# Second attention: seven of thirteen key blocks multiplied in plain f32, six split in two units

## The diff under test

The blocks multiplied in plain f32 go from 4 to 7, those split from 9 to 6. There are two split units of three blocks each instead of three; ScalarE makes the high part of the first and VectorE that of the second. The fourth unit becomes the third and has blocks 6 to 12. The places of the `pv` steps of blocks 6 to 12 in TensorE's order follow from `SPLIT`, and the copies of the values on ScalarE are three instead of four, the last of seven blocks.

```diff
--- before.py
+++ after.py
@@ -1045,8 +1045,8 @@
         for i, (kind, j) in enumerate((("kt", 0), ("qt", 0), ("kt", 1), ("kt", 2), ("kt", 3), ("qt", 1))):
             put("pe", at + 0.6 + 1.2 * i, kind, g, j)
             put("act", at + 1.6 + 1.2 * i, kind, g, j)
-    for j in range(4):
-        put("act", (4.8, 6.8, 8.8, 13.4)[j], "values", 0, j)
+    for j in range(NU):
+        put("act", (4.8, 6.8, 13.4)[j], "values", 0, j)
     put("pool", -24, "values")
     for n in range(pairs):
         at = KT * n
@@ -1062,8 +1062,7 @@
             put("pe", at + 13.7 + (0.65 * c if c < SPLIT else 0.65 * SPLIT + 1.2 * (c - SPLIT)), "pv", n, c)
         put("act", at + 4.2, "high", n, 0)
         put("dve", at + 6.8, "high", n, 1)
-        put("dve", at + 9.8, "high", n, 2)
-        for j, low in enumerate((5.7, 8.6, 11.5)):
+        for j, low in enumerate((5.7, 8.6)):
             put("pool", at + low, "low", n, j)
         put("act", at + 25.3, "take", n)
     last = KT * pairs
@@ -1077,9 +1076,10 @@
     return {e: [s for _, s in sorted(w, key=lambda x: x[0])] for e, w in work.items()}
 
 
-UNITS = [range(0, 3), range(3, 6), range(6, 9), range(9, 13)]
-SPLIT, WHOLE = 9, 4
-HIGH = {"act": (0,), "dve": (1, 2)}
+UNITS = [range(0, 3), range(3, 6), range(6, 13)]
+NU, NL = len(UNITS), len(UNITS) - 1
+SPLIT, WHOLE = 6, 7
+HIGH = {"act": (0,), "dve": (1,)}
 
 
 def second_attention(nc, x, out, ctxT, mask, alibi, wq, wkv, wo):
@@ -1177,7 +1177,7 @@
 
         def unit_of(c):
 
-            return [u for u in range(4) if c in UNITS[u]][0]
+            return [u for u in range(NU) if c in UNITS[u]][0]
 
         def high_of(eng, pair, u):
 
@@ -1266,7 +1266,7 @@
                 pool.wait_ge(al_step, q + 1)
                 nc.gpsimd.tensor_tensor(lo, alibi_s[:, q, :, :], hi, ALU.subtract).then_inc(const_ok, 1)
             pool.wait_ge(const_ok, 12)
-            pool.sem_inc(low_ok, 3)
+            pool.sem_inc(low_ok, NL)
 
             def batch(part, b, order):
                 for kind, n, j, nxt in order:
@@ -1304,7 +1304,7 @@
                                                     k_rows[n % 2][:, :, 0:HD1], ALU.subtract).then_inc(k_low, 1)
                     elif kind == "values":
                         is_free(pool, part, b, ("kv", 0, 3, 1), 1)
-                        pool.wait_ge(v_ok, nb * 4 + C)
+                        pool.wait_ge(v_ok, nb * NU + C)
                         stand(pool, pool_passed)
                         for i in range(G1):
                             v = kv_raw[:, :, P // 2 + i * HD1:P // 2 + (i + 1) * HD1]
@@ -1398,15 +1398,15 @@
                             pe.wait_ge(taken, nb * PAIRS + n + C)
                         unit = unit_of(j)
                         if j == UNITS[unit][0]:
-                            if unit < 3:
-                                pe.wait_ge(low_ok, (nb * PAIRS + n + 1) * 3 + unit + 1)
+                            if unit < NL:
+                                pe.wait_ge(low_ok, (nb * PAIRS + n + 1) * NL + unit + 1)
                             else:
                                 pe.wait_ge(exp_ok, nb * CHUNK + n * KT + KT + C + CBANKS - 1)
                             if n == 0:
-                                pe.wait_ge(v_ok, nb * 4 + unit + 1 + C)
+                                pe.wait_ge(v_ok, nb * NU + unit + 1 + C)
                         first = n // (PAIRS // 2)
                         v = vv[:, j, first:first + G1, :, :].rearrange("p g c d -> p (g c d)")
-                        if unit < 3:
+                        if unit < NL:
                             nc.tensor.matmul(ps_o[:, :], v, prob_hi[:, j, :], start=j == 0, stop=False)
                             mm = nc.tensor.matmul(ps_o[:, :], v, prob_lo[:, j, :], start=False, stop=False)
                         else:
@@ -1482,7 +1482,7 @@
                                            kv_raw[:, :, n * HD1:(n + 1) * HD1]).then_inc(k_high, 1)
                         nc.scalar.copy(t[:, :, OFF:OFF + 1], mask_next[:, :].unsqueeze(2)).then_inc(k_high, 1)
                     elif kind == "values":
-                        act.wait_ge(pv_done, nb * PAIRS * 4 - 4 + j + 1 + CP)
+                        act.wait_ge(pv_done, nb * PAIRS * NU - NU + j + 1 + CP)
                         act.wait_ge(v_split, nb * G1 + G1 + C)
                         k = units(j)
                         nc.scalar.copy(vv[:, k, :, :, :].rearrange("p k g c d -> p (k g c d)"),
@@ -1496,23 +1496,23 @@
                             act.wait_ge(bias_ok, nb + 1 + C)
                         unit = unit_of(j)
                         if j == UNITS[unit][0]:
-                            if unit < 3:
-                                act.wait_ge(low_ok, (nb * PAIRS + n) * 3 + unit + 1)
+                            if unit < NL:
+                                act.wait_ge(low_ok, (nb * PAIRS + n) * NL + unit + 1)
                             else:
-                                act.wait_ge(pv_done, (nb * PAIRS + n - 2) * 4 + 4 + CP)
+                                act.wait_ge(pv_done, (nb * PAIRS + n - 2) * NU + NU + CP)
                         act.wait_ge(columns_full, nb * CHUNK + n * KT + j + 1)
-                        to = prob[:, j, :] if unit < 3 else prob_whole[n % 2][:, j - SPLIT, :]
+                        to = prob[:, j, :] if unit < NL else prob_whole[n % 2][:, j - SPLIT, :]
                         nc.scalar.activation(to, ps_c[:, (n * KT + j) % CBANKS, :], ACT.Exp,
                                              bias=bias[:, j:j + 1], scale=1.0).then_inc(exp_ok, 1)
                     elif kind == "high":
                         k = units(j)
-                        act.wait_ge(pv_done, (nb * PAIRS + n - 1) * 4 + j + 1 + CP)
+                        act.wait_ge(pv_done, (nb * PAIRS + n - 1) * NU + j + 1 + CP)
                         act.wait_ge(exp_ok, nb * CHUNK + n * KT + k.stop + C + CBANKS - 1)
                         nc.scalar.copy(prob_hi[:, k, :], prob[:, k, :]).then_inc(high_act, 1)
                     elif kind == "take":
 
                         own, i = lanes(n)
-                        act.wait_ge(pv_done, (nb * PAIRS + n) * 4 + 4 + CP)
+                        act.wait_ge(pv_done, (nb * PAIRS + n) * NU + NU + CP)
                         if n == 0:
                             all_full(act, part, b)
                             act.wait_ge(normed, 2 * b + C)
@@ -1560,7 +1560,7 @@
                     elif kind == "high":
 
                         k = units(j)
-                        dve.wait_ge(pv_done, (nb * PAIRS + n - 1) * 4 + j + 1 + CP)
+                        dve.wait_ge(pv_done, (nb * PAIRS + n - 1) * NU + j + 1 + CP)
                         dve.wait_ge(exp_ok, nb * CHUNK + n * KT + k.stop + C + CBANKS - 1)
                         nc.vector.tensor_tensor(prob_hi[:, k, :], prob[:, k, :], prob[:, k, :], ALU.max).then_inc(high_dve, 1)
                     elif kind == "spread":
```

## What the kernel has to compute

```python
def _L1_xattn_ref(query, key, value, mask, Wq, Wk, Wv, Wo):      # key = value = the context, 1601 rows
    G, Hpg, dh = 4, 4, 16                                        # 16 query heads on 4 key/value heads
    Q = (query @ Wq).reshape(b, q_len, G, Hpg, dh)
    K = (key @ Wk).reshape(b, kv_len, G, dh)
    V = (value @ Wv).reshape(b, kv_len, G, dh)
    scores = jnp.einsum('bqghd,bkgd->bghqk', Q / math.sqrt(dh), K)
    scores = scores + m * rel[None, None, None]                  # ALiBi: slope of the head times (key - query)
    scores = jnp.where(mask[:, None, None, None, :], scores, neg)
    w = jax.nn.softmax(scores, axis=-1)
    out = jnp.einsum('bghqk,bkgd->bqghd', w, V)
    return out.reshape(b, q_len, G * Hpg * dh) @ Wo
```

## The kernel as it stood

| | |
|---|---|
| median of 3 runs | 4040.02 us (4036.6 to 4042.06) |
| the profiled execution, its own time | 4040.59 us |
| its span in the profile | 4038.7 us |
| mean granted clock of TensorE | 0.934 of full speed |
| PE busy, whole span | 3511.6 us (87%) |
| DVE / ACT / POOL busy, whole span | 2785.8 / 2634.7 / 2397.1 us |
| from 2360 to 3500 us (second attention): PE, DVE, ACT, POOL busy | 1043.86, 815.49, 771.38, 764.46 of 1140 us |

### Its profile

One profiled execution on the slowest core, in us unless ns is written; L12 is line 12 of the kernel. 1 busy time (PEld: TensorE's weight loads), 2 busy tenths in 40 slices (PEclk: granted clock), 3 DMA queues, 4 the chain that ended last, 5 costly groups with the idle time before them and its releaser, 6 DMA issues. The chain is left out here.

```text
span 4038.7 us, 69540 instructions
## 1 busy us (share of the span) xinstructions
PE 3511.6 (87%) x20492; PEld 3055.5 (76%) x20492; DVE 2785.8 (69%) x4010; ACT 2634.7 (65%) x5371; POOL 2397.1 (59%) x1351
## 2 busy tenths in 40 slices
PE   5999999999999999999857689999999999964994
PEld 4988889988889888899846466666666666644994
DVE  4777777777778677777749577767676677753553
ACT  4777777877777777778622166666666666633772
POOL 1675666666666666666610166757666677636665
PEclk9999999999999999999979789989999999977997
DMA  4655656565565565655520100000000000025663
GB/s 131 171 136 151 164 147 182 132 160 152 140 186 138 156 161 140 179 146 140 140 67 20 36 20 23 0 23 3 20 23 0 22 23 0 3 89 193 224 225 116
DMA packets 296578, 422.17 MB, mean 105 GB/s; under 512 B 102944, under 2 KB 268832, under 8 KB 290720
## 3 DMA queue, kind: packets, MB, share of 16 engines
q1 hardware_dynamic: 252208, 355.33, 32.0%
q10 hardware_dynamic: 40960, 54.56, 5.2%
q0 software_dynamic: 3072, 8.39, 0.6%
HBM read 175.23 MB, written 39.32 MB: 53 GB/s over the span
## 5 line engine op out<-in xcount | busy, mean ns | idle before, releaser
L399 POOL TENSOR_TENSOR a_pt_lo<-a_pt_lo,a_pt_hi 128x768 fp32r<-128x768 f32 (+1 forms) x512 | 1012.8, 2013 | 672.1 <-ACT a_pt_hi L579 672.1
L1322 POOL TENSOR_TENSOR a_prob_lo<-a_prob,a_prob_hi 128x1536 fp32r<-128x1536 f32 x192 | 695.9, 3632 | 350.5 <-ACT a_prob_hi L1511 231.3
L1554 DVE TENSOR_REDUCE a_tops<-a_ps_s 128x1 f32<-128x804 f32 x512 | 500.1, 988 | 326.3 <-PE a_ps_s L1383 323.6
L684 DVE CUSTOM_DVE_ANT_0 a_prob<-a_ps_s,a_mask 128x832 f32<-128x832 f32 x512 | 506.5, 1013 | 92.8 <-PE a_ps_s L414 46.5
L673 DVE STREAM_TRANSPOSE a_prob<-a_prob 128x1664 f32<-128x1664 f32 x256 | 486.0, 1899 | 56.0 <-ACT a_prob L584 35.3
L584 ACT ACTIVATE a_prob<-a_prob,a_negmax 128x1664 f32<-128x1664 f32 x256 | 431.8, 1687 | 113.5 <-DVE a_negmax L691 81.9
L412 PE MATMUL a_ps_o<-a_pt_hi,a_v_hi 128*128 128x256 f32 x1664 | 484.5, 291 | 20.3 <-POOL a_pt_lo L399 19.2
L413 PE MATMUL a_ps_o<-a_pt_hi,a_v_lo 128*128 128x256 f32 x1664 | 472.2, 284 | 0.0
L414 PE MATMUL a_ps_o<-a_pt_lo,a_v_hi 128*128 128x256 f32 x1664 | 469.8, 282 | 0.0
L1392 PE MATMUL a_ps_c<-a_qq,a_kk 69*128 69x512 f32 x832 | 422.9, 520 | 53.4 <-ACT a_prob_whole L1505 39.7
L412 PE MATMUL a_ps_s<-a_k_hi,a_q_hi 128*128 128x416 f32 x1024 | 393.1, 384 | 85.5 <-DVE a_top L684 83.5
(11 more groups left out here) (284 smaller groups left out, 8985.5 us busy)
## 6 DMA issues: line engine op xcount, KB each, us to landing
a_pt_lo<-a_prob SPq DMA_DIRECT2D x1536, 104.0 KB, 3.0
a_pt_lo<-a_prob ACTq DMA_DIRECT2D x512, 104.0 KB, 3.2
f_w_raw<-in_w SPq DMA_DIRECT2D x23, 1536.0 KB, 6.5
f_w_raw<-in_w SPq DMA_DIRECT2D x23, 768.0 KB, 8.3
a_wq_g<-in_wq SPq DMA_DIRECT2D x32, 512.0 KB, 3.7
a_wo_g<-in_wo SPq DMA_DIRECT2D x32, 512.0 KB, 3.8
ctx_own<-in_ctxT SPq DMA_DIRECT2D x8, 1664.0 KB, 8.3
a_ctx_lo<-ctx_own SPq DMA_DIRECT2D x8, 1664.0 KB, 8.8
```

The lines of the kernel that those rows point to most:

```text
L399: nc.gpsimd.tensor_tensor(lo, f(lo), f(hi), ALU.subtract).then_inc(pt_low, 1)
L684: nc.vector.tensor_tensor_reduce(prob[head % SIDES][:, q, k].rearrange("p (c k) -> p c k", c=2), ps_s[:, 2 * c:2 * c + 2, 0:CW0], maskt[:, ...
L1322: nc.gpsimd.tensor_tensor(prob_lo[:, k, :], prob[:, k, :], f(prob_hi[:, k, :]), ALU.subtract).then_inc(low_ok, 1)
L1554: nc.vector.tensor_reduce(tops[:, n % 2, j // 2, j % 2:j % 2 + 1], ps_s[:, j % SBANKS, :, 0:CW], AX.XY, ALU.max).then_inc(scored, 1)
```

## A guess before measuring

The prediction took TensorE, with short stops, to bound the second attention. Added passes +77 us, relief -42, later end +13, less 10 for overlap with waits for ScalarE gave +38 us: 4078 us, between 4010 and 4130.

## Measured

Run time went up by 0.93%.

With the change the kernel takes 4075.16 us (median of 4; 4073.1 to 4080.93) against 4038.31 us before; the ratio is 1.0093, with a 95% interval from 1.0076 to 1.0111. It is slower by about 37 us. The profiled execution has a span of 4071.6 us and a mean granted clock of 0.939.

The account below looks back on a forecast made before the run.

Parts of the forecast that it names:

- What sets the pace: Second attention: TensorE sets it with short stops, busy 92% of a 19.9 us pair; neither VectorE nor GpSimd limits alone.
- The price of a block: TensorE: a plain f32 block takes two passes of 0.59 us against two of 0.39 us split, 0.40 us more.
- What it comes to: TensorE: three more f32 blocks add 1.2 us a pair, +77 us over 64 pairs.
- What the relief of VectorE and GpSimd is worth: One high and one low part fewer: half the row-maxima waits and a third of the slow clock won, -42 us.
- The later end: Last block of a pair 1.65 slots later, ScalarE's result copy just before needed exponentials: 0.2 us a pair, +13 us.
- The sum: Whole kernel: 77 - 42 + 13 = +48 us, less 10 for passes falling into ScalarE waits: +38 us, 4078 us.
- The way to the other side: Second attention: VectorE stops vanish, clock stays full, 32 us less, 4008 us; faster by over 0.2% had chance 0.25.

Follow-up runs that it names:

- the end undone: Kernel after the change with its seven plain f32 blocks 0.925 slots apart instead of 1.2, last at slot 23.15 instead of 24.8: 4009.47 us, 0.9927 of before.

## Afterwards

### Why the number was right, and three of its terms were not

The change multiplies three more key blocks of each pair as plain f32 on TensorE, and takes a high part from VectorE and a low part from GpSimd (the relief). The main cause of the slowdown is neither of these but the new place of a pair's last multiplication. It followed from the split at six: with blocks 6 to 12 at 1.2 slots each (a slot is a place for one key block in the fixed order, 13 a pair), the last stands at slot 24.8 instead of 23.15, and ScalarE's copy of the result stands at 25.3. ScalarE works in order, so it stood in front of that copy (101.4 us in all against 19.4 before) with an exponential behind it that TensorE needed. With the seven f32 blocks placed 0.925 slots apart, so that the last is at 23.15 again, and nothing else changed, the kernel took 4009.5 us: 66 us less than with the change as it was made, and faster than before (0.9927, interval 0.9907 to 0.9947). The late end by itself, given to the kernel before, cost about 47 us (4086.8 against 4040.2 us; 1.0124, interval 1.0103 to 1.0144). In both cases the spacing of the f32 blocks changed with the end, and no run moved the last one alone; but two different spacings with the end at 24.8 made ScalarE wait 101 and 111 us, and two with it at 23.15 made it wait 17 and 19 us. The added passes alone undone, with relief and late end kept, were not run. Against the kernel before, in six of the eight batch elements, TensorE was busy 33 us longer (906 against 873 us) and idle 4 us less: the added passes are there, and the late end took back the idle time and the clock that the relief would have won.

The forecast was 4078 us and slower; measured were 4075.2 us, inside the range of 4010 to 4130 us. The steps behind it:

- **What sets the pace: right.** TensorE, with short stops of which some are VectorE's and some ScalarE's. After the change, from 2500 to 3400 us, those for the row maxima were gone (21.4 us before) and those for the exponentials of the whole blocks had doubled (33.4 to 66.3 us).
- **The price of a block: right. What it comes to: wrong, too large.** A plain f32 block takes 0.86 us in the trace against 0.46 for the split form (its matmuls start 0.23 us apart), so the 0.40 us forecast for each of 192 blocks, 77 us of TensorE time, is there by the spacing of the starts. But with the relief in place and an early end, these passes cost 41 us (3968 to 4009 us): in six of the eight batch elements TensorE was busy 46 us longer and idle 10 us less. Without the relief they cost nothing: with an early end 4053 us with fp32r passes and 4040 us with f32 (1.0030 against 0.9997, intervals apart), with the late one 4087 and 4075 us. The places of the blocks differ a little within each of these pairs of kernels. The step that failed is that added time on a busy engine is counted in full, less 10 us.
- **What the relief of VectorE and GpSimd is worth: mechanism right, size wrong.** Forecast were 42 us, 16 of waits for row maxima and 26 of clock. Alone, with TensorE's work and order as before, the relief gave 72 us, and putting that work back took 85 us. Of the 61 us that it makes in six of the eight batch elements (901.4 against 962.5 us), about 49 are the granted clock (0.98 against 0.93, an estimate from both) and about 12 waits. These 12 us are 0.25 us a pair, the half of the waits that was forecast. The clock was taken as a third of the 1.2 us a pair that the slow level cost, 0.4 us, and came to 1.0 us: that is the part of this term that failed.
- **The later end: mechanism right, size wrong by five times.** Forecast were 13 us, 0.2 us a pair, beside a stop of 0.59 us that the row read for it puts down to the exponential; nothing in the rows said how far it would grow. It cost 66 us with f32 blocks and the relief, 1.0 us a pair, and about 47 us in the kernel before. ScalarE's wait in front of the copy alone went from 0.3 to 1.6 us a pair (17.2 and 101.4 us in 64 pairs).
- **The sum: right by luck, because the errors cancelled.** By the order before, relief, passes, end the runs give -72 + 41 + 66 = +35 us, where the forecast had -42 + (77 - 10) + 13 = +38 us: 30 us too little for the relief, 26 too much for the passes and 53 too little for the end. In another order the shares are others: with the late end the relief was worth nothing (4074.8 us with the removed work put back, 4075.2 us without). The waits for row maxima came back then, 27.3 us from 2320 to 3400 us, and the stops for the exponentials fell from 78.3 to 52.7 us. No single number is the price of any of the three.
- **The way to the other side, that the stops vanish and the clock comes back, 4008 us:** with the early end the kernel came to it (4009.5 us), though its granted clock in the stage was 0.97 and not full. What kept the change from it is the stop at the end of a pair, that was counted with 13 us.

Six batch elements with the end undone, and then of the change as made, between the stores of their results (PE, PEld, DVE, ACT, POOL busy, granted clock, DMA share, GB/s):

```profile
2496.90:3434.80 937.90, 879.42 (x3626) 615.46 (x3625) 570.96 (x636) 642.86 (x1068) 430.61 (x241) 0.97 0.06 15
```

```profile
2509.60:3492.60 983.00, 906.15 (x3625) 633.46 (x3624) 571.32 (x637) 645.64 (x1069) 429.77 (x241) 0.95 0.06 14
```

All engines have the same work, and VectorE, ScalarE and GpSimd are as long busy. The 45 us between them are about half clock (937.9 x 0.97 = 910 and 983.0 x 0.95 = 934 us at full clock, an estimate as rounded) and half stops. By busy time it is 27 us busy and 18 us idle.

What stays open: why the kernel with TensorE's work and order of before, and the removed work put back, took 12 us more than before with the same work on the engines; its waits between the engines for these blocks are others. No run took the high part away alone or the low part alone, so what each of the two is worth is open as well.

### What to carry to other kernels

When a change moves a step in one engine's fixed order, look at which engine waits for that step in order and at what it has behind it: here 1.65 slots turned a gain of 31 us into a loss of 35 us, at the same work. Prices of work added on one engine and taken from another don't add where both end in the same stops; run the corners (one part undone, one alone) before a variant is dropped. Where TensorE stops often, a stop can cost itself and the granted clock after it (here 12 and 49 us), so size the clock from its own row rather than as an afterthought. And look at the shortest of an operation beside its mean: VectorE's high part took 2.66 us in the mean and 1.75 us alone, and the difference was GpSimd's.

### What the runs showed of the hardware

The granted clock of TensorE can change with work on other engines alone, but need not. Six batch elements of each kernel, in us; the clock is the granted one:

| kernel | stretch | PE busy | PE idle | DVE, POOL busy | clock |
|---|---|---|---|---|---|
| before | 953.9 | 872.9 | 81.0 | 678, 639 | 0.93 |
| before, late end | 979.7 | 881.4 | 98.3 | 683, 630 | 0.93 |
| TensorE as before, relief | 901.4 | 833.0 | 68.4 | 572, 432 | 0.98 |
| the same, work put back | 962.5 | 878.7 | 83.8 | 682, 639 | 0.93 |
| f32 blocks, early end, relief | 937.9 | 879.4 | 58.5 | 571, 431 | 0.97 |
| the same, work put back | 964.0 | 897.1 | 66.9 | 673, 641 | 0.96 |
| after (f32 blocks, late end, relief) | 983.0 | 906.2 | 76.9 | 571, 430 | 0.95 |
| the same, work put back | 981.8 | 904.5 | 77.3 | 688, 620 | 0.96 |

With the same 3627 matmuls in the same order the relief raised the clock from 0.93 to 0.98. With f32 blocks it gave 0.01, and with the late end nothing, where TensorE's idle time stayed the same too. Which of the stops bring the clock down isn't shown. Both of the levels, 1.2 and 2.4 GHz, are in the trace of before: at 2949 us, behind a stop of 1.78 us for a row maximum, the granted clock is 0.50 and a column matmul takes 0.63 us; at 2956 us it is 1.00 and such a matmul takes 0.39 us.

VectorE's high part isn't of one length. In the kernel with TensorE's work and order of before and the relief, from the answer for its tile (ns: least, median, most):

```profile
L1570 DVE TENSOR_TENSOR a_prob_hi<-a_prob x64: 1748/3262/3904, 2332.1 to 3493.4; 128x1536 fp32r<-128x1536 f32 x64
```

With both high parts in the kernel before it went up to 4519 ns. The operation reads two inputs from SBUF, and the time at which it ends shows what it waits for. Of these 64, 57 began while GpSimd made a low part (3.45 us), and every one of them ended 1.61 to 1.63 us after that low part ended, whether it took 1.89 us or 3.90 us in all; the seven that no GpSimd operation overlapped took 1.75 us each. By the Trainium skill (SBUF — State Buffer, Terms) VectorE and GpSimd share a port pair under a lock that is held for a whole instruction, and the one that comes second waits; the trace agrees, with nearly the whole 1.75 us behind GpSimd's end.

In the kernel before this lies behind the stop of 1.78 us:

```profile
2942.86 3.45 POOL L1322 TENSOR_TENSOR a_prob_lo<-a_prob,a_prob_hi 128x1536 fp32r<-128x1536 f32 x1 [1.69 <-DVE a_prob_hi L1565]
...
2944.75 3.17 DVE L1565 TENSOR_TENSOR a_prob_hi<-a_prob 128x1536 fp32r<-128x1536 f32 x1
...
2947.85 1.89 DVE L1554 TENSOR_REDUCE a_tops<-a_ps_s 128x1 f32<-128x804 f32 x2
...
2948.89 1.04 PE L1383 MATMUL a_ps_s<-a_kk,a_qq 70*128 70x402 f32 x2 [1.78 <-DVE a_tops L1554]
```

GpSimd's low part ends at 2946.31, VectorE's high part at 2947.92, 1.61 us later, and only then come the row maximum and TensorE's next row block. In 1.75 us the high part would have ended 1.42 us earlier, by an estimate from these rows. So a low part taken from GpSimd can shorten VectorE's work too.
